# A fused conditional-residual kernel: loads of the start reordered, Q on 64 columns, U gathered sooner, part of a bias product on VectorE

**Profile.** The page is one execution under the profiler, slowest core; times in us unless marked ns, Lnnn a source line. Parts: engine busy times, 40 slices in busy tenths (PEclk is TensorE's granted clock), DMA queues, the critical chain, the costliest instruction groups (busy, mean ns, idle before and its releaser), DMA issues.

```text
span 342.5 us, 7616 instructions
## 1 busy us (share of the span) xinstructions
PE 334.4 (98%) x1587; PEld 269.7 (79%) x1587; DVE 247.1 (72%) x501; ACT 229.4 (67%) x636; POOL 186.2 (54%) x284
## 2 busy tenths in 40 slices
PE   7999999999999999999999999999999999999995
PEld 7845578678888888888888888888888888888884
DVE  2689598877677777777778777676777777777644
ACT  1149657867677777777776878676877777766640
POOL 1207899656556554556555555565555545565420
PEclk9999999999999999999999999999999999999999
DMA  7996874999888888988888897879788888886632
GB/s 200 414 407 164 194 282 97 265 312 284 261 240 246 264 211 262 248 251 242 251 238 256 229 266 236 235 248 260 235 238 260 220 270 232 253 239 198 185 123 93
DMA packets 53522, 82.28 MB, mean 240 GB/s; under 512 B 22513, under 2 KB 23026, under 8 KB 52866
## 3 DMA queue, kind: packets, MB, share of 16 engines
q1 hardware_dynamic: 47904, 62.81, 63.3%
q0 software_dynamic: 5296, 18.91, 17.8%
q10 hardware_dynamic: 306, 0.39, 0.4%
HBM read 62.16 MB, written 19.92 MB: 240 GB/s over the span
## 4 chain that ended last, share of the span: by engine, by line
PE 82%; DMA 9%; SPq 3%; DVE 2%; issue 1%; ACT 1%; DVEq 0%; ACTq 0%
PE bank L448 49%; PE bank L398 12%; PE bank L317 10%; PE bank L454 4%; PE bank L455 4%; DMA u_table<-wt 4%; PE bank L380 2%; DMA s_sb<-sum_batch 2%; DMA w_f<-w_batch 1%; DMA w_batch<-w_rows 1%; DMA sum_batch<-wbase_sb 1%; SPq L256 1%; SPq L251 1%; PE bank L428 1%; DVE x_hl L630 1%
## 5 line engine op out<-in xcount | busy, mean ns | idle before, releaser
L448 PE MATMUL bank<-n,x_hl 128*128 128x512 f32 x768 | 189.6, 395 | 0.0
L448 PEld LDWEIGHTS bank<-n,x_hl 128*128 128x128 f32 x768 | 140.0, 188 | 28.7
L954 POOL TENSOR_TENSOR zs<-zw 128x128 f32<-128x128 f32 x64 | 44.7, 699 | 107.1 <-DVE zw L776 106.9
L786 DVE SCALAR_TENSOR_TENSOR out_sb<-s_sb,beta_cols,bank 128x512 f32<-128x512 f32 x63 | 47.1, 747 | 60.2 <-issue 43.1
L933 POOL DMA_INDIRECT r_sb<-r_table,r_at x64 | 66.1, 1032 | 10.1 <-issue 3.2
L398 PE MATMUL bank<-g_hl,l_hl 128*128 128x512 f32 x189 | 53.7, 392 | 0.2 <-DVE out_sb L786 0.2
L630 DVE TENSOR_TENSOR x_hl<-x_f,x_hl 128x512 fp32r<-128x512 f32 x64 | 50.5, 789 | 2.1 <-ACT x_hl L516 0.8
L499 ACT CAST w_b<-w_table 128x64 fp32r x128 | 24.4, 243 | 41.2 <-issue 41.2
L529 ACT CAST g_hl<-bank 128x512 fp32r<-128x512 f32 x64 | 37.2, 582 | 16.0 <-PE bank L455 15.8
L493 ACT CAST u_sb<-u_table 128x256 fp32r x128 | 45.4, 402 | 1.2 <-issue 1.2
L630 DVE TENSOR_TENSOR g_hl<-bank,g_hl 128x512 fp32r<-128x512 f32 (+1 forms) x65 | 43.9, 676 | 2.3 <-ACT g_hl L529 2.3
(11 more groups left out here) (119 smaller groups left out, 292.7 us busy)
## 6 DMA issues: line engine op xcount, KB each, us to landing
x_f<-xt SPq DMA_DIRECT2D x64, 256.0 KB, 3.7
s_sb<-sum_batch SPq DMA_DIRECT2D x128, 128.0 KB, 3.3
out<-out_sb SPq DMA_DIRECT2D x63, 256.0 KB, 4.6
w_f<-w_batch SPq DMA_DIRECT2D x32, 128.0 KB
w_batch<-w_rows SPq DMA_DIRECT2D x1, 1792.0 KB, 7.4
u_table<-wpt SPq DMA_DIRECT2D x2, 512.0 KB, 5.7
wbase_sb<-wbase SPq DMA_DIRECT2D x1, 1024.0 KB, 8.8
n_sb<-w3t SPq DMA_DIRECT2D x1, 1024.0 KB, 10.9
```

Source lines behind the costliest of these rows:

```text
L448: nc.tensor.matmul(g_ps[even][:, :], x_hl[j][:, k, xp, :], n13[:, k, np_, :], start=(k == 0 and xp == 0 and np_ == 0), stop=False)
L786: nc.vector.scalar_tensor_tensor(out_sb[slot], s_sb[slot][:, :], beta_cols[:, bass.ds(t, 1)], out_ps[even][:, :], ALU.mult, ALU.add).then_ ...
L954: nc.gpsimd.tensor_tensor(zs[even][:, :], zw[even][:, 0:128], zw[even][:, 128:256], ALU.add).then_inc(zs_ready, 1)
```

**Timings so far.**

| | before |
|---|---|
| median of 3 runs, us | 344.12 (344.01 to 344.61) |
| profiled execution, its time / its span, us | 344.59 / 342.5 |
| TensorE matmul busy, us | 334.4 (98%) |
| VectorE busy, us | 247.1 (72%) |
| ScalarE busy, us | 229.4 (67%) |
| GpSimd busy, us | 186.2 (54%) |
| granted TensorE clock | 1.0 of full speed |
| mean DMA traffic, GB/s | 240 |

**Computes.**

```python
x = x + einsum('bct,bcd->bdt', x, W0[subject]) + bias[subject][:, :, None]
x = x + base(x) + lora(x)      # W_base; (A[e], B_w[e]) of rank 16 between Wt and Wp, scaled by scaling[e]
x = x + einsum('bct,bcd->bdt', x, W2[condition])
x = x + x @ W3.T + (x @ A3[a].T) @ Bm[a].T * s3[a]
```

**Modification.** The two loads of W0 leave ScalarE's queue and follow wt and bmt in SyncE's; the load of the adapter indices waits for the second half of wpt. The gather of w2_rows waits for a1t instead of w3t. Of x only pair 0 is fetched in the load phase, pairs 1 to 3 after the high half of the R table is stored. Q is made on 64 columns and doubled as VectorE scales it. On VectorE the diagonal of n3 moves up, the scaling of q3 and the addition to W0 move behind qa_lo, chunks 2 and 3 of the bias product are added after x_low(0, 0), and evacuate_l(0, 0) moves from before the v_pick operations to behind picks() in pair 0. On ScalarE the two gathers of U move up ahead of n13_high(2), with waits on the parts of U alone. On TensorE the sums over pg_f change places with channel_products(0, 0, 0). GpSimd multiplies six chunks instead of eight and adds VectorE's part; its last two come in pair 0.

```diff
--- before.py
+++ after.py
@@ -21,6 +21,7 @@
 U_BANK = (1, 2, 3, 6)
 FIRST = PEEL * 2 * GP
 CHUNKS = 8
+BETA_STEPS = (1, 2, 5, 7, 9, 11)
 
 f32, f32r, i32 = mybir.dt.float32, mybir.dt.float32r, mybir.dt.int32
 EN = mybir.EngineType
@@ -168,6 +169,7 @@
         a3t_sb = in_u_table(4608, KT, E3 * RK)
         q_sb = in_u_table(5120, KT, 2, E1 * RK)
         u_f = s_sb
+        beta_part = [s_sb[i][:, :] for i in range(2)]
         qa_hi, qa_lo = g_all[:, 1, 0, :], g_all[:, 1, 1, :]
         qn_hi, qn_lo = g_all[0:E1 * RK, 0, 0, :], g_all[0:E1 * RK, 0, 1, :]
         q3_sb, qn_sb = out_all[:, 0, :], out_all[:, 1, :]
@@ -202,11 +204,12 @@
         u_done, u_f_ready, u_hi_ready = sem("u_done"), sem("u_f_ready"), sem("u_hi_ready")
         n13_done, n13_hi_ready, n13_ready = sem("n13_done"), sem("n13_hi_ready"), sem("n13_ready")
         pg_done, pg_f_ready, p_hi_ready, p_ready = sem("pg_done"), sem("pg_f_ready"), sem("p_hi_ready"), sem("p_ready")
-        u_table_ready = sem("u_table_ready")
+        u_table_ready, u_low_ready = sem("u_table_ready"), sem("u_low_ready")
         v_done, v_ready, own_a_ready = sem("v_done"), sem("v_ready"), sem("own_a_ready")
         pick_e_ready, picked_done, pick_a_ready = sem("pick_e_ready"), sem("picked_done"), sem("pick_a_ready")
         sum_done, sum_ready, sum_stored = sem("sum_done"), sem("sum_ready"), sem("sum_stored")
         beta_step, beta_ready = sem("beta_step"), sem("beta_ready")
+        beta_part_step = sem("beta_part_step")
         beta_turned, beta_cols_ready = sem("beta_turned"), sem("beta_cols_ready")
         s_loaded = [sem(f"s_loaded{i}") for i in range(GP)]
         dve_self, pool_self = sem("dve_self"), sem("pool_self")
@@ -237,9 +240,11 @@
             sp.dma_start(a3t_sb, a3t).then_inc(loaded["a3t"], 16)
             sp.dma_start(wbase_sb[:], wbase).then_inc(loaded["wbase"], 16)
             sp.dma_start(n3_sb[:], w3t).then_inc(loaded["w3t"], 16)
-            sp.dma_start(q3_sb, bmt).then_inc(loaded["bmt"], 16)
             sp.dma_start(a1t_sb, a1t).then_inc(loaded["a1t"], 16)
             sp.dma_start(wt_sb, wt).then_inc(loaded["wt"], 16)
+            sp.dma_start(q3_sb, bmt).then_inc(loaded["bmt"], 16)
+            for copy in range(2):
+                sp.dma_start(w0_f[64 * copy:64 * copy + 64, :, :], w0t).then_inc(loaded["w0"], 16)
 
             def fetch_x(t, j):
                 sp.dma_start(x_f[j][:, :, :].rearrange("p k n -> p (k n)"),
@@ -262,9 +267,10 @@
                 sp.dma_start(r_table[RANKS * hl:RANKS * hl + E1 * RK, :], qn_part.bitcast(f32)).then_inc(table_stored, 16)
                 sp.dma_start(r_table[RANKS * hl + E1 * RK:RANKS * hl + RANKS, :], q3_part.bitcast(f32)).then_inc(table_stored, 16)
 
-            for j in range(GP):
+            fetch_x(0, 0)
+            store_r_table(0, r_hi_ready, qn_hi, q3_hi)
+            for j in range(1, GP):
                 fetch_x(j, j)
-            store_r_table(0, r_hi_ready, qn_hi, q3_hi)
             store_r_table(1, r_lo_ready, qn_lo, q3_lo)
             sp.wait_ge(w2_plus_i, 1)
             sp.dma_start(w2_batch[0:FIRST, :], w2_rows[0:FIRST, :]).then_inc(w2_first_stored, 16)
@@ -329,10 +335,8 @@
                 pe.wait_ge(wpt_loaded[half], 16)
                 for m in range(KT):
                     for k in range(KT // 2 * half, KT // 2 * (half + 1)):
-                        last = nc.tensor.matmul(
-                            bank[m][:, 0:128], wpt_sb[:, k, cols(m)],
-                            bwt_sb[:, k, :].rearrange("p (o n) -> p o n", o=1).to_broadcast([128, 2, E1 * RK]),
-                            start=(k == 0), stop=(k == KT - 1))
+                        last = nc.tensor.matmul(bank[m][:, 0:E1 * RK], wpt_sb[:, k, cols(m)], bwt_sb[:, k, :],
+                                                start=(k == 0), stop=(k == KT - 1))
                     if half:
                         last.then_inc(q_done, 1)
 
@@ -405,9 +409,9 @@
             pe.wait_ge(n13_ready, 1)
             z_product(0, 0, 0)
             pe.wait_ge(u_f_ready, KT)
-            channel_products(0, 0, 0)
             pe.wait_ge(pg_f_ready, 2)
             accumulate(bank[4][:, 0:RANKS], lambda k: ones[:, :], lambda k: pg_f[:, k, :]).then_inc(v_done, 1)
+            channel_products(0, 0, 0)
             pe.wait_ge(n13_ready, 2)
 
             def picked_coupling():
@@ -475,9 +479,6 @@
         @block.scalar
         def _(act):
             act.dma_start(subj_i[:, :], subjects).then_inc(loaded["subjects"], 16)
-            for copy in range(2):
-                act.dma_start(w0_f[64 * copy:64 * copy + 64, :, :], w0t).then_inc(loaded["w0"], 16)
-            act.dma_start(adapters_sb[:, :, :], adapters.to_broadcast([128, 2, B])).then_inc(loaded["adapters"], 16)
 
             def load_subjects(h, j):
                 return nc.values_load_multi_w_load_instructions(
@@ -535,6 +536,8 @@
 
             act.wait_ge(ones_ready, 1)
             nc.scalar.copy(ones_r[:, :], ones[:, :]).then_inc(ones_r_ready, 1)
+            act.wait_ge(wpt_loaded[1], 16)
+            act.dma_start(adapters_sb[:, :, :], adapters.to_broadcast([128, 2, B])).then_inc(loaded["adapters"], 16)
             act.wait_ge(loaded["subjects"], 16)
             first_subjects = [load_subjects(0, j) for j in range(GP)]
             second_subjects = [load_subjects(1, j) for j in range(GP)]
@@ -581,12 +584,14 @@
             act.wait_ge(p_ready, 1)
             spread_p(1)
             n13_high(1)
-            w2_high(0, 0)
-            n13_high(2)
-            x_high(1, 1, 1)
-            act.wait_ge(u_table_ready, 3 * KT)
+            act.wait_ge(u_table_ready, 2 * KT)
+            act.wait_ge(u_hi_ready, KT)
+            act.wait_ge(u_low_ready, KT)
             gather_u(first_combos[0], 0, 0)
             gather_u(first_combos[1], 1, 1)
+            n13_high(2)
+            w2_high(0, 0)
+            x_high(1, 1, 1)
             n13_high(3)
             z_swap(0, 0)
             x_high(2, 2, 1)
@@ -658,7 +663,7 @@
                 dve.wait_ge(q_done, m + 1)
                 nc.vector.tensor_tensor(
                     q_sb[:, m, :, :].rearrange("p c (e r) -> p c e r", e=E1),
-                    bank[m][:, 0:128].rearrange("p (c e r) -> p c e r", e=E1, r=RK),
+                    bank[m][:, 0:E1 * RK].rearrange("p (o e r) -> p o e r", o=1, e=E1).to_broadcast([128, 2, E1, RK]),
                     scale1_sb[:, :].rearrange("p (o e i) -> p o e i", o=1, i=1).to_broadcast([128, 2, E1, RK]), ALU.mult
                 ).then_inc(q_ready, 1)
 
@@ -674,6 +679,10 @@
             dve.wait_ge(loaded["adapters"], 16)
             nc.vector.scalar_tensor_tensor(combo_sb[:, :], adapters_sb[0:1, 1, :], float(E1), adapters_sb[0:1, 0, :],
                                            ALU.mult, ALU.add).then_inc(combo_ready, 1)
+            dve.wait_ge(loaded["w3t"], 16)
+            for k in range(KT):
+                diag = slice(128 * k, 128 * k + 128)
+                nc.vector.tensor_tensor(n3_sb[:, k, diag], n3_sb[:, k, diag], ident[:, :], ALU.add).then_inc(n3_ready, 1)
             a_by_pair = adapters_sb[:, 1, :].rearrange("p (q b) -> p q b", b=2)
             e_by_pair = adapters_sb[:, 0, :].rearrange("p (q b) -> p q b", b=2)
             for hl in range(2):
@@ -681,10 +690,6 @@
                     rows = slice(64 * hl + RB * b, 64 * hl + RB * b + RB)
                     nc.vector.tensor_scalar(r_of_a[rows, :], a_by_pair[rows, :, b], r_row[rows, 1:2], r_row[rows, 0:1],
                                             ALU.mult, ALU.add).then_inc(r_row_ready, 1)
-            dve.wait_ge(loaded["w3t"], 16)
-            for k in range(KT):
-                diag = slice(128 * k, 128 * k + 128)
-                nc.vector.tensor_tensor(n3_sb[:, k, diag], n3_sb[:, k, diag], ident[:, :], ALU.add).then_inc(n3_ready, 1)
             dve.wait_ge(r_row_ready, 11)
             for hl in range(2):
                 for b in range(2):
@@ -696,14 +701,17 @@
             dve.wait_ge(pg_done, 1)
             nc.vector.tensor_tensor(pg_f[:, :, E1 * RK:], bank[4][:, :].rearrange("p (m r) -> p m r", m=KT), a3t_sb, ALU.add
                                     ).then_inc(pg_f_ready, 1)
-            dve.wait_ge(loaded["bmt"], 16)
-            nc.vector.tensor_scalar(q3_sb, q3_sb, scale3_sb, None, ALU.mult).then_inc(q3_ready, 1)
             for k in range(KT):
                 diag = slice(128 * k, 128 * k + 128)
                 last = nc.vector.tensor_tensor(wbase_sb[:, k, diag], wbase_sb[:, k, diag], ident[:, :], ALU.add)
             last.then_inc(n1_ready, 1)
             dve.wait_ge(qn_done, 1)
             nc.vector.tensor_copy(qn_sb, bank[7][:, :]).then_inc(qn_ready, 1)
+            dve.wait_ge(qa_hi_ready, 1)
+            dve.wait_ge(qa_ready, 2)
+            minus_hi(qa_lo, qa_sb[:, :, :].rearrange("p e c -> p (e c)"), qa_hi).then_inc(qa_lo_ready, 1)
+            dve.wait_ge(loaded["bmt"], 16)
```

(69 more changed lines are left out.)

**After the run.** Slower: a run takes 0.77% more time than it did.

The changed kernel takes 347.19 us (median of 6 runs, 346.53 to 352.1) against 344.37 us before (6 runs, 344.01 to 345.14): ratio 1.0077, 95% interval 1.005 to 1.0104. The ratio is taken without the run of 352.1 us, which was in the slow state. Faster, 343.5 us, was forecast. The profiled execution is one of the longer ones, 350.04 us with a span of 347.8 us, so it shows more waits than the median has.

What follows compares the result with a forecast made beforehand. TensorE, busy for 98% of the span, was taken as the bound, so only gaps of the first 65 us could be given back: 344.1 - 1.35 + 0.7, about 343.5 us, range 342.4 to 344.8.

Steps and rivals of the forecast that it cites:

- Three gaps: TensorE's waits for gathered U (0.5 us), for beta (0.5 us) and in the load phase (0.35 us) shrink, together 1.35 us.
- The wait for the gathered U: TensorE's 0.5 us wait goes, since the gathers no longer stand behind the fetch of w2.
- the term: Load phase: 512 KB fewer ahead of wt; TensorE gains 0.35 us, limited by the bank VectorE empties at 28.79 us.
- The wait for beta: TensorE's 0.7 us wait shrinks by 0.5 us, as VectorE's fold no longer waits 0.41 us for GpSimd.
- The one wait that was named: Second channel product, at 45.49 us, waits for evacuate_l(0, 0), now behind picks(): stall of 0.7 us, from 0.3 to 1.4.
- The way to a slower kernel that was named: Late W0 and adapter indices hold VectorE 1 us ahead of pt_hl and U, stall 1.4 us: 345.2 us; slower 0.21.

Runs made afterwards that it cites:

- both costs taken away: Changed kernel without GpSimd's addition of VectorE's part and chunk 4, and with evacuate_l(0, 0) back behind z_sum(0, 0): ratio 0.9938 to the kernel before, 342.34 us.

**Why the prediction was wrong.**

The forecast was 343.5 us, 0.6 us faster; measured was a ratio of 1.0077, 2.7 us slower, outside the range of 342.4 to 344.8 us. The main cause, which the sum did not contain: two VectorE operations on which the first products of pairs 0 and 1 wait were held up by GpSimd's bias operations of 38.3 to 42.3 us. VectorE's low part of w2 took 2.75 us instead of 0.85 and that of x of pair 1 took 1.75 instead of 0.93; TensorE stood still for 0.92 + 1.16 us. With these GpSimd operations left out (a part of the bias is then missing), the kernel ran at 0.9969 of the kernel before, 3.7 us faster than the change as made. VectorE's delay went on through GpSimd's z mask and the picks to the evacuation of L (VectorE's reduction that empties the bank of the second channel product), which the change had put behind them: that product started 2.99 us late. With only the evacuation put back, the ratio was 1.0025.

Point by point:

- Three gaps were to shrink, by 1.35 us together. They did, and by more. The wait for the gathered U is gone. At the start TensorE was 1.17 us ahead at 28 us, not 0.35: the term was mis-sized because I took VectorE's list up to the bank's release as fixed at 28.79 us, while it released at 28.00 us. The row of 28.10 us in the kernel before says that VectorE itself had waited 0.19 us for a TensorE product there, so its list was not a fixed bound. With U, the lead was 2.08 us at 38 us. The wait for beta is gone too, and not only as TensorE came late: the complete kernel with the evacuation put back and one bias product moved into GpSimd's idle time (0.9986 of the kernel before) reached beta at 61.91 us, 0.47 us earlier than the kernel before, and did not wait. What the gains are worth is seen with both costs taken away: 0.9938 of the kernel before, 2.1 us, with part of the bias missing.
- The step that failed is the count of new waits: one was named, for the evacuation of L, now behind the picks (the operations that pick adapter columns), and there were four, two for the low parts of w2 and x (0.92 + 1.16 us), that for the evacuation, and 0.4 us for pick_a, which is gone in both kernels with the evacuation put back. I took VectorE's durations from the rows before; those held for GpSimd's operations as they then lay. GpSimd worked there before too, from 36.32 to 41.85 us, but VectorE's low part of w2 was ready 0.30 us before the end of one operation, went ahead of the next and was through in 0.85 us. After the change it was ready 0.10 us behind the start of one and was held through that and the next. These GpSimd operations cost 3.7 us with the evacuation as the change has it (1.0077 against 0.9969) and 3.0 us with it put back (1.0025 against 0.9938).
- The one wait that was named was put at 0.7 us, from 0.3 to 1.4. Its mechanism is right, its size too small. It was 0.51 us in the profiled execution only because TensorE had come late already, by the two new waits and by 1.08 us of half clock. Put back alone, this operation gave 1.8 us (1.0077 to 1.0025); put back with GpSimd's operations left out, it gave 1.07 us (0.9969 to 0.9938). In its new place it stands behind z_lo, and so behind GpSimd's z mask, which waits for GpSimd's bias operations: with all eight bias products on GpSimd, as before the change, that wait was 3.15 us.
- The way to a slower kernel that was named, W0 and the adapter indices arriving late and holding VectorE up, was the wrong rival: VectorE waited 1.2 us for the indices at 12.7 us, and TensorE's next product still started at 14.40 us, 1.73 us earlier than before; VectorE's low part of pt_hl began at 24.27 us, against 24.30 before.
- The alignment came from several parts of the change. Fetching x of pairs 1 to 3 between the two stores of the R table delays GpSimd's gathers from 30.7 to 32.7 us and its operations with them; with x fetched in the load phase again, the ratio fell to 1.003 (interval 1.000 to 1.006). Moving two chunks to VectorE was not the cause: undone alone, the ratio stayed at 1.0071. The change also dropped the wait of each GpSimd multiplication for the addition ahead of it, and with it gaps of 0.07 to 0.08 us in which VectorE had got in; what that alone did was not tested.
- The half clock (0.72 and 0.50 of full speed from 42 to 46 us, 1.08 us more for 12 products) is not the cause: the next product had to wait for the evacuation of L anyway, until 48.48 us, and a run with the same two waits kept 1.00. What lengthened the profiled execution to 350.04 us is a wait of 1.82 us up to 73.11 us and half clock behind it. The runs do not order by clock: 346.53 us had a mean of 0.995 of full speed and 347.33 us had 1.0.

The low parts of w2 and of x, with both inputs in SBUF, took 0.69 us with GpSimd idle and up to 2.75 us beside it; that of n, with one input in PSUM, took 0.68 us beside GpSimd's operation of 38.80 us in the kernel before. This is what the Trainium skill states, page "SBUF — State Buffer", section "Who interferes with whom": a VectorE instruction with two SBUF inputs contends with a GpSimd instruction that reads SBUF, and one with at most one SBUF input, outside the 2-port modes, does not. The traces agree.

The granted clock was at 0.50, 1.2 GHz, after TensorE had stood still for 2.1 us in two waits, and at 1.00 after the same waits in another kernel's run. The Trainium skill, page "TensorE: Matmul & The Clock Gate", section "What's actually happening", says that an idle array is given 1.2 GHz and a busy one 2.4. The first run agrees; the second shows that waits of this size do not always bring it down.

**What to carry to other kernels.**

A duration of VectorE read beside GpSimd work holds only for that alignment: before pulling a product forward, list which VectorE operations with two SBUF inputs now gate it, and which GpSimd operations will run beside them. Put slack GpSimd work where VectorE handles PSUM inputs or idles. Gaps between GpSimd operations may help: VectorE got in at each gap of 0.07 to 0.08 us at which it was ready, but no run tested gaps alone. An operation that frees a bank for TensorE should not stand behind a chain that passes through another engine, however short its own row is.

**What the runs showed of the hardware.**

- Held by a GpSimd operation, VectorE's low parts of w2 and x ended 0.54 to 0.56 us after it, in the six kernels with such a hold (before the change: 39.27 against 38.72 us and 40.72 against 40.17 us).
- With no gap between two GpSimd operations, VectorE was passed over twice: it was ready at 38.42 us, GpSimd's first ended at 39.62 us, and VectorE's ended only at 41.17 us, 0.55 us after GpSimd's second (40.62 us). So it lost 2.1 us (2.75 - 0.69) with the change as made, and 1.7 us (2.40 - 0.69) with the evacuation put back. With the bias product as before it did get in at such a place: GpSimd's addition ended at 40.51 us, its multiplication, on record from 40.46 us, took 1.50 us instead of 1.04, and VectorE's operation ended at 41.05 us. What decides stays open.
- The order is not always that way: with the bias product as before, VectorE's w2_low took 0.69 us and it was GpSimd's addition beside it that took 1.75 us instead of 1.3.
- The comparison of 64x128 int32 elements (pick_e) took 0.97 to 0.98 us beside a GpSimd addition and ended 0.08 us after it, before the change (45.92 against 45.84 us) as after it (47.37 against 47.29 us): as though it too waited for GpSimd, with one tensor input. The end 0.08 us after the addition holds in other kernels too (45.55 against 45.47 us with x fetched early); no run has this operation with GpSimd idle.
- The same two waits of TensorE (0.92 or 0.94 us, and 1.16 us) brought the granted clock to 0.50 in one execution and left it at 1.00 in another.
- 64 instead of 128 columns in the Q products did not shorten the weight loads that set their pace: 32 loads took 3.75 us after, against 1.86 + 1.86 us before in two runs of 16, and the matmuls 3.80 us against 2.02 + 2.05 us.
